# One core: the first pass of a transformer layer joined with its attention in one block, with part of the splitting of k moved into the first quad

### What is the reference?

```python
s = einsum('bhtd,bhsd->bhts', q, k)
s = s - s.mean(axis=-1)
s = s / (abs(s).mean(axis=-1) + 1e-06) * score_gain
s = where(causal, s, -1000.0)
r = maximum(s, 0.0) ** 4
att = r / (r.sum(axis=-1) + 1e-06)
y = einsum('bhts,bhsd->bhtd', att, v)
x = x + 0.5 * ffn(layernorm(x)); x = x + y @ W_proj + b_proj; x = x + 0.5 * ffn(layernorm(x))
```

### What does the change do?

The two blocks become one, so each engine goes from its part of the first pass straight on to its part of attention. The block's end is replaced by waits: TensorE waits for the constants, for x and for the last reads of the banks that attention fills first, GpSimd for the last items. The second item of v comes before the last item of q and k, and its halves are interleaved with it on TensorE. ScalarE rounds q's middle part ahead of k's high part; the subtraction, rounding and subtraction that make k's middle and low parts for batch 1 move into quad 0, behind its steps 0 and 2 (VectorE) and step 0 (ScalarE), with waits ahead of the steps that write over their arena. The three small operations of the slope move from the start of attention into the first pass.

```diff
--- before.py
+++ after.py
@@ -195,7 +195,7 @@
         m.gate_loaded = sem("gate_loaded")
         m.shared_loaded, m.experts_loaded = sem("shared_weights_loaded"), sem("expert_weights_loaded")
         m.down_loaded, m.attention_loaded = sem("down_weights_loaded"), sem("attention_weights_loaded")
-        m.operands_zeroed = sem("operands_zeroed")
+        m.operands_zeroed, m.attention_made = sem("operands_zeroed"), sem("attention_constants")
         m.parts_stored = sem("parts_stored")
         m.qk_loaded = [sem("qk_loaded0"), sem("qk_loaded1")]
         m.first_heads_loaded = sem("first_heads_loaded")
@@ -203,8 +203,8 @@
         f1_norm = layer_norm(nc, m, sem, "f1", Arena(m, NORM_AT), None, NSPAN)
         project = Project(nc, m, sem, layer_norm(nc, m, sem, "qkv", Arena(m, NORM_AT), None, NSPAN), q_dram, k_dram)
         weights = (w_attn, b_attn, w_proj, b_proj, score_gain, w_gate, w_up, w_down, sw_gate, sw_up, sw_down)
-        first_pass(nc, m, sem, First(nc, m, sem, start, f1_norm, project), lambda sp: load_weights(m, sp, *weights))
-        attention(nc, m, sem, q_dram, k_dram, att_dram, project, out)
+        first = First(nc, m, sem, start, f1_norm, project)
+        layer(nc, m, sem, first, lambda sp: load_weights(m, sp, *weights), q_dram, k_dram, att_dram, out)
 
 
 NORM_WORDS = NT * (C + 3)
...
@@ -344,6 +344,9 @@
 
     for n in range(QUARTERS):
         link(nc.gpsimd.memset(m.den[B - 1][n * HB:n * HB + N_HEAD, :], 0.0))
+
+
+ATTENTION_MADE = 4 + 2 + 1 + QUARTERS
 
 
 def span_stats(nc, m, i, stats_ready):
@@ -622,7 +625,7 @@
 
 
         ffn = lambda lo, hi: [("ffn", n) for n in range(lo, hi)]
-        self.items = ffn(0, 17) + [("qk", 0), ("qk", 1)] + ffn(17, 20) + [("v", 0), ("qk", 2), ("qk", 3), ("v", 1)]
+        self.items = ffn(0, 17) + [("qk", 0), ("qk", 1)] + ffn(17, 20) + [("v", 0), ("qk", 2), ("v", 1), ("qk", 3)]
         self.nth_item = {n: r for r, (kind, n) in enumerate(self.items) if kind == "ffn"}
 
     span_of = staticmethod(lambda n: n // HCH)
@@ -676,9 +679,9 @@
                                                m.identb[:, :])
                 last.then_inc(self.wt_ready, 1)
 
-        def item(r):
+        def gate_half(r):
             kind, n = self.items[r]
-            gate, up = self.gate_ps[r % 2], self.up_ps[r % 2]
+            gate = self.gate_ps[r % 2]
             if kind == "ffn":
                 i, c = self.span_of(n), self.chunk_of(n)
                 x = m.xnT[:, i * SPAN:(i + 1) * SPAN]
@@ -690,24 +693,37 @@
             elif kind == "qk":
                 pe.wait_ge(m.attention_loaded, 16 * ATTENTION_DMAS)
                 pe.wait_ge(project.norm.xnT_ready, n + 1)
+            else:
+                pe.wait_ge(project.norm.xnT_ready, 2 * n + 1)
             if r >= 2:
                 pe.wait_ge(self.silu_ready, r - 1)
             if kind == "ffn":
-                first = nc.tensor.matmul(gate, m.WG[:, c * P:(c + 1) * P], x, start=True, stop=True)
+                last = nc.tensor.matmul(gate, m.WG[:, c * P:(c + 1) * P], x, start=True, stop=True)
             elif kind == "qk":
-                first = project.rows("q", n, gate)
+                last = project.rows("q", n, gate)
             else:
-                first = project.values(2 * n, gate)
-            first.then_inc(self.gate_ready, 1)
+                last = project.values(2 * n, gate)
+            last.then_inc(self.gate_ready, 1)
+
+        def up_half(r):
+            kind, n = self.items[r]
+            up = self.up_ps[r % 2]
             if r >= 2:
                 pe.wait_ge(self.prod_ready, r - 1)
             if kind == "ffn":
-                second = nc.tensor.matmul(up, m.WU[:, c * P:(c + 1) * P], x, start=True, stop=True)
+                i, c = self.span_of(n), self.chunk_of(n)
+                last = nc.tensor.matmul(up, m.WU[:, c * P:(c + 1) * P], m.xnT[:, i * SPAN:(i + 1) * SPAN],
+                                        start=True, stop=True)
             elif kind == "qk":
-                second = project.rows("k", n, up)
+                last = project.rows("k", n, up)
             else:
-                second = project.values(2 * n + 1, up)
-            second.then_inc(self.up_ready, 1)
+                pe.wait_ge(project.norm.xnT_ready, 2 * n + 2)
+                last = project.values(2 * n + 1, up)
+            last.then_inc(self.up_ready, 1)
+
+        def item(r):
+            gate_half(r)
+            up_half(r)
 
         def spread_weights(n):
             i, c, k = self.span_of(n), self.chunk_of(n), self.nth_routed(n)
@@ -782,10 +798,11 @@
             down(n)
         turn_back(NSPAN - 1)
         item(23)
-        pe.wait_ge(project.norm.xnT_ready, 3)
+        gate_half(24)
         project.transpose(pe, 3, self.attention_xt_ps[3])
-        item(24)
-        item(25)
+        gate_half(25)
+        up_half(24)
+        up_half(25)
 
     def scalar(self, act):
         nc, m, s, project = self.nc, self.m, self.norm, self.project
@@ -892,35 +909,34 @@
         item(23)
         root(project.norm, 3)
         norm_last_tile(nc, m, project.norm, act, 3)
+        item(24)
         project.take(act, 3, self.attention_xt_ps[3])
-        item(24)
-        act.wait_ge(self.silu_ready, 25)
+        item(25)
+        act.wait_ge(self.silu_ready, 26)
         project.high_part(act, "q", 1)
+        project.middle_part(act, "q", 1)
         act.wait_ge(project.k_centred, 2)
         project.high_part(act, "k", 1)
-        item(25)
-        project.middle_part(act, "q", 1)
-        project.middle_part(act, "k", 1)
-
-    def gpsimd(self, pool, sem):
+
+    def gpsimd(self, pool):
         nc, project = self.nc, self.project
         self.start.gpsimd(pool)
         nc.gpsimd.memset(self.wT.bitcast(F32), 0.0).then_inc(self.wT_zeroed, 1)
 
         pool.wait_ge(self.parts_ready, 2)
-        attention_constants(nc, self.m, sem, pool)
+        attention_constants(nc, self.m, pool)
         minus = nc.gpsimd.tensor_tensor
         project.rest_part(pool, minus, "q", 0)
         project.low_part(pool, minus, "q", 0)
         project.low_part(pool, minus, "k", 0)
         pool.wait_ge(self.silu_ready, 23)
         project.v_full(minus, 0, project.v_raw).then_inc(project.v_out, 1)
+        pool.wait_ge(self.silu_ready, 25)
+        project.v_full(minus, 2, project.v_raw).then_inc(project.v_out, 1)
         project.rest_part(pool, minus, "q", 1)
         project.low_part(pool, minus, "q", 1)
-        pool.wait_ge(self.silu_ready, 26)
-        project.v_full(minus, 2, project.v_raw).then_inc(project.v_out, 1)
-
-    def vector(self, dve):
+
+    def vector(self, dve, finish):
         nc, m, s, project = self.nc, self.m, self.norm, self.project
         link = Chain(dve, self.chain)
         spans = lambda half: range(self.PER_B * half, self.PER_B * (half + 1))
@@ -1043,6 +1059,7 @@
                 weigh(later)
             if n == 9:
                 project.signs(dve, link)
+                finish.slope(dve)
             if n in (12, 13):
                 norm_vector(nc, m, project.norm, dve, n - 12)
             if n == 15:
@@ -1056,41 +1073,14 @@
         item(23)
         norm_vector(nc, m, project.norm, dve, 3)
         item(24)
-        dve.wait_ge(self.prod_ready, 25)
+        item(25)
+        dve.wait_ge(self.prod_ready, 26)
         project.centre_k(link, 1)
-        item(25)
-        project.rest_part(dve, nc.vector.tensor_tensor, "k", 1)
-        project.low_part(dve, nc.vector.tensor_tensor, "k", 1)
-
-
-def first_pass(nc, m, sem, first, load):
-
-    with nc.Block() as block:
...
-        @block.sync
-        def _(sp):
-            first.start.sync(sp)
-            load(sp)
-            first.project.store_and_load(sp)
-
-
-def attention(nc, m, sem, q_dram, k_dram, att_dram, project, out):
-
+
+
+def layer(nc, m, sem, first, load, q_dram, k_dram, att_dram, out):
+
+    start, project = first.start, first.project
     a = Arena(m)
     Q, K, masks, Vq = m.Q, m.K, m.masks, m.Vq
 
@@ -1164,6 +1154,9 @@
                 if not first_quad(q):
                     store(q)
 
+            start.sync(sp)
+            load(sp)
+            project.store_and_load(sp)
             sp.sem_inc(sums_free, 1)
             sp.wait_ge(m.qk_loaded[0], 16 * LOAD_DMAS)
             project.store(sp, 1)
@@ -1268,10 +1261,17 @@
                     if first_quad(q) and (r, g) == (0, FIRST_HEADS):
                         pe.wait_ge(m.qk_loaded[buf], 16 * LOAD_DMAS)
                     for kind in ("lower", "upper"):
+                        if first_quad(q) and (r, g, kind) == (0, 0, "upper"):
+
+                            pe.wait_ge(first.prod_ready, len(first.items))
                         fill(q, buf, r, g, kind)
                     for piece in plan(q, r)[g]:
                         add_piece(*piece)
 
+            first.tensor(pe)
+            pe.wait_ge(m.attention_made, ATTENTION_MADE)
+            pe.wait_ge(first.x_added, NSPAN)
+            pe.wait_ge(first.silu_ready, len(first.items))
```

(26 more changed lines are left out.)

### What did one profiled run look like?

The page is one execution under the profiler, slowest core; times in us unless marked ns, Lnnn a source line. Parts: engine busy times, 40 slices in busy tenths (PEclk is TensorE's granted clock), DMA queues, the critical chain, the costliest instruction groups (busy, mean ns, idle before and its releaser), DMA issues.

```text
span 464.5 us, 13512 instructions
## 1 busy us (share of the span) xinstructions
PE 408.8 (88%) x5034; PEld 189.8 (41%) x5040; DVE 380.6 (82%) x929; ACT 340.6 (73%) x609; POOL 292.8 (63%) x214
## 2 busy tenths in 40 slices
PE   2998889854899999899999999999999978999895
PEld 1333334431344444444444444444444444434342
DVE  5766565657999999999999999999999976846643
ACT  3653255834999999999999999999999724463321
POOL 3004932515989999999999999999999940020000
PEclk9999999985999999999999999999999997999999
DMA  8000001353705106114033051061003100000001
GB/s 201 9 0 1 1 1 46 95 99 102 137 5 89 41 1 105 26 31 79 19 62 67 3 98 31 3 103 25 3 9 83 38 11 0 1 1 23 23 0 47
DMA packets 18239, 19.97 MB, mean 43 GB/s; under 512 B 4904, under 2 KB 10632, under 8 KB 18184
## 3 DMA queue, kind: packets, MB, share of 16 engines
q1 hardware_dynamic: 17896, 19.18, 19.7%
q10 hardware_dynamic: 288, 0.01, 0.0%
HBM read 13.02 MB, written 6.03 MB: 41 GB/s over the span
## 4 chain that ended last, share of the span: by engine, by line
PE 35%; ACT 18%; DVE 12%; issue 10%; ACTq 1%; DVEq 0%
PE bank L1207 14%; PE bank L1244 10%; ACT bank L1340 8%; ACT arena L1350 6%; DVE arena L1310 4%; PE bank L1608 3%; PE bank L1574 3%; PE bank L1578 2%; DVE bank L1316 2%; DVE arena L1846 1%; ACT arena L1329 1%; PE bank L1514 1%; ACT arena L1354 1%; DVE arena L1853 1%; PE bank L1586 0%
## 5 line engine op out<-in xcount | busy, mean ns | idle before, releaser
L1376 POOL TENSOR_TENSOR arena<-arena 128x1024 f32<-128x1024 f32 (+1 forms) x144 | 241.0, 1706 | 17.4 <-ACT arena L1350 16.7
L1310 DVE SCALAR_TENSOR_TENSOR arena<-bank,masks 128x512 f32<-128x512 f32 x288 | 180.7, 691 | 4.3 <-PE bank L1207 4.3
L1350 ACT ACTIVATE arena<-arena 128x1024 f32<-128x1024 f32 (+1 forms) x160 | 147.8, 958 | 0.8 <-DVE arena L1310 0.2
L1207 PE MATMUL bank<-Q,K 128*32 128x512 bf16 (+3 forms) x1536 | 97.2, 332 | 21.4 <-PEq L1068 9.2
L1340 ACT ACTIVATE bank<-bank 128x1024 f32<-128x1024 f32 (+5 forms) x144 | 90.0, 625 | 6.7 <-PE bank L1207 6.2
L1207 PE MATMUL bank<-K,Q 128*32 128x512 bf16 (+3 forms) x1536 | 93.8, 330 | 0.0
L1316 DVE TENSOR_SCALAR_CACHE_REDUCE bank<-bank 128x896 f32<-128x896 f32 (+4 forms) x112 | 84.7, 789 | 0.0
L1244 PE MATMUL bank<-arena,Vq 128*32 128x512 f32 (+3 forms) x768 | 77.0, 486 | 0.0
L1207 PEld LDWEIGHTS bank<-Q,K 128*32 128x32 bf16 x1536 | 37.5, 96 | 87.7 <-issue 31.8
L1244 PE MATMUL bank<-arena,ones_rows 128*32 128x512 f32 (+3 forms) x640 | 59.4, 464 | 0.0
L1207 PEld LDWEIGHTS bank<-K,Q 128*32 128x32 bf16 x1536 | 40.1, 97 | 29.0 <-DVE arena L1310 6.2
(11 more groups left out here) (188 smaller groups left out, 477.8 us busy)
## 6 DMA issues: line engine op xcount, KB each, us to landing
Q<-q_parts SPq DMA_DIRECT2D x21, 192.0 KB
K<-k_parts SPq DMA_DIRECT2D x14, 128.0 KB
att<-arena SPq DMA_DIRECT2D x28, 64.0 KB, 1.6
q_parts<-arena SPq DMA_DIRECT2D x6, 256.0 KB, 2.9
k_parts<-arena SPq DMA_DIRECT2D x6, 256.0 KB, 2.9
K<-k_parts SPq DMA_DIRECT2D x7, 192.0 KB
K<-k_parts SPq DMA_DIRECT2D x18, 64.0 KB
X<-in_L_attn_x SPq DMA_DIRECT2D x4, 256.0 KB, 4.4
```

Source lines behind the costliest of these rows:

```text
L1207: last = nc.tensor.matmul(m.bank[j:j + 32, at + lo:at + hi], left[par][:, g, blk * P + j:blk * P + j + 32], right[par][:, g, s0:s0 + hi - ...
L1310: nc.vector.scalar_tensor_tensor(Y(r, g)[:, y0:y0 + SPAN], m.bank[:, at:at + SPAN], 0.0, mask, ALU.max, ALU.mult).then_inc(relu_done, 1)
L1350: nc.scalar.activation(z, Y(r, g)[:, tile_low(r) - off(r):T - off(r)], ACT.Square)\
L1376: nc.gpsimd.tensor_tensor(z, z, z, ALU.mult).then_inc(fourth_p, 1)
```

### How long did it take before?

| | before |
|---|---|
| time, median of 3 | 467.62 us (465.9 to 469.6) |
| profiled execution: time, span | 466.43 us, 464.5 us |
| TensorE matmul busy | 408.8 us, 88% |
| VectorE busy | 380.6 us, 82% |
| ScalarE busy | 340.6 us, 73% |
| GpSimd busy | 292.8 us, 63% |
| mean granted TensorE clock | 0.978 of full |

### What did the forecast say?

The prediction took the block's end to hold TensorE at the seam and VectorE's chain to bound quad 0; 8.0 us less 3.5 to 5.1, plus small terms, gave about 4.3 us gain: 463.3 us, range 460.5 to 466.3.

### What happened to the run time?

Faster: a run takes 1.1% less time than it did.

The changed kernel took 462.32 us, median of 9 runs (461.8 to 464.81); the kernel before took 467.73 us beside it (465.9 to 469.6). The ratio is 0.989, 95% interval 0.9869 to 0.9912. Timed a second time it gave 0.9937 (0.9907 to 0.9966). Over all 19 runs of the one and 47 of the other the means are 463.66 and 467.98 us: 4.3 us less, 0.9%.

What follows compares the result with a forecast made beforehand.

Steps and rivals of the forecast that it cites:

- within 1%: Case for the whole kernel's time: it stays within 1% of the kernel before; chance 0.51.
- faster by over 1%: Case for the whole kernel's time: over 1% less than the kernel before; chance 0.43.
- The first rectification starts 8.0 us earlier.: Start of quad 0: VectorE's first rectification, at 111.43 us before, follows k's centring at 103.41 us, 8.0 us earlier.
- The centring was held by GpSimd anyway, so k's columns may come later.: End of first pass: k's columns come about 1 us later, but GpSimd's subtraction sets the centring's end, unchanged at 103.41 us.
- 3.5 to 5.1 us come back inside quad 0,: Quad 0, VectorE: k's two subtractions cost 1.23 and 2.30 us, plus up to 1.6 us from GpSimd working beside them.
- 0.3 us of the block's end and VectorE's short first waits come on top.: Seam and start of quad 0: these add to the 2.9 to 4.5 us gain, bringing it to about 4.3 us.
- A lead at the seam reaches the end.: From quad 0 to the end: VectorE and ScalarE are nearly always busy in later quads, so a lead should last.
- The sum.: Whole kernel: 8.0 less 3.5 to 5.1 us, a gain of 2.9 to 4.5, about 4.3 with the small terms.
- The rival that GpSimd would hold VectorE's subtractions by several us each: Quad 0: GpSimd's earlier multiplications delay VectorE and ScalarE, seam returns over 8 us, kernel 469 us; no separate chance given.

### Why was the prediction right?

The forecast was 463.3 us, a gain of about 4.3, with "within 1%" slightly ahead of "faster by over 1%". The first timing gave 462.32 us, and the mean of all runs is 4.3 us below the kernel before. The main cause is the one that was named: the end of the first block held attention back behind work that only batch 1 needs, and without it VectorE begins quad 0 earlier and keeps the lead. With everything else of the change kept and only the two blocks restored, the kernel took 468.03 us, ratio 0.9981 to the kernel before, against 0.989 and, timed again, 0.9937. In the traces the seam, counted from a small VectorE operation ahead of it that all kernels have to ScalarE's first copy of the sums, was 99.5 us before and 93.9 after the change, and 97.3 with the two blocks restored: 3.3 of the 5.5 us. Of the other 2.2, 0.95 is no work of the change (see the first point), and what is left, some 1.2 us, goes to the moved splitting of k and the new order of v.

- **The first rectification starts 8.0 us earlier.** On the span's axis it starts 7.6 us earlier (111.43 and 103.80). Counted from that operation, it starts 9.0 us earlier (56.32 us behind it before, 47.28 after). 0.95 of that is not a mechanism of the change: in the profile before, two matmuls for q ran at half the rate (two in 2.04 us instead of 1.10), at a granted clock of 0.50 between 96.0 and 98.4 us, and the splitting stood behind them. With v put last again, TensorE's order of before, they ran at the full rate all the same, at a clock of 1.00. Without that the term is 8.1 us.
- **The centring was held by GpSimd anyway, so k's columns may come later.** Right. The new order brings them 0.9 us later than the old one does in the same kernel. In the second profile of the changed kernel they came 1.4 us later than in the first, and the centring ended at the same time. With GpSimd's subtractions for q cut to 8 columns the centring's first operation fell from 1.54 to 0.16 us and the first rectification came 1.4 us earlier; the seam fell by 2.2 us.
- **3.5 to 5.1 us come back inside quad 0,** as the two subtractions move onto VectorE's path. Measured 2.27 and 1.88, together 4.15 us. 4.00 of it is on the chain of waits; the rest overlaps the operations beside it.
- **0.3 us of the block's end and VectorE's short first waits come on top.** The 0.3 us is counted twice: the first rectification of before already stands behind the block's end, so the 8.0 us hold it. The waits are real. From the first rectification to VectorE's hand-over to ScalarE it was 13.77 us before and 17.24 after, 3.47 more and not 4.00: 0.35 us is one wait that VectorE had behind TensorE, which had restarted at a granted clock of 0.50 after 9.2 idle us. The last 0.2 us lie in pairs of operations that follow one another a little closer after the change; what sets that was not looked into.
- **A lead at the seam reaches the end.** It does, on the span's axis: 4.16 us at VectorE's hand-over to ScalarE in quad 0, 4.11 at the first copy of the sums, 4.13 at the last. (The evidence named for it, VectorE busy 39.95 of 40.40 us "in a later quad", is right as a share, but the stretch is longer than a quad, which takes 31.97 us.) With k's subtractions cut, 1.9 us more lead at the first copy was 1.9 us at the last.
- **The sum.** The seam gave 5.5 us, or 4.6 without the half-speed matmuls. In the profiles the start of the kernel took back 1.2 to 1.4 us, which I did not forecast: TensorE's matmuls came to their shorter duration later. That the means meet the forecast gain of 4.3 us to 0.1 us is in part luck: by their medians the two timings gave 5.4 and 2.4 us, and in the profiles the 0.95 us of half-rate matmuls and the late start were both unforeseen and nearly cancel. What the prediction left out is TensorE's clock, whose changes fall in other places in each profile and move the time by as much as the terms of the sum. The rival that GpSimd would hold VectorE's subtractions by several us each was right in kind, not in size: the first was held by 1.0 us, by GpSimd's own subtraction for q, and the second by 0.65 us, by a multiplication, measured against the 1.23 us that one takes alone.

Moving k's subtractions into quad 0 is the smaller part: with them ahead of attention in the joined block the kernel took 464.94 us, with the seam 1.7 us longer, because VectorE then stood still for 1.12 us twice, waiting for ScalarE's roundings, while its second subtraction took 0.65 us less. Putting v ahead of the last q and k is worth 0.9 us of seam, and not where it was looked for: with v last the first rectification is only 0.17 us later, but k's second subtraction takes 2.81 instead of 1.88 us, since GpSimd's later addition for v packs its multiplications closer (this is read from the trace; no run isolates it). In the time neither stands apart: with v last the kernel took 463.99 us, and the ratios of the two, 0.9935 and 0.9929, are as that of the changed kernel timed again, 0.9937.

How much of the time's difference between the first and the second timing of the same kernel (0.989 and 0.9937) is clock and how much anything else is open: only one execution of each is traced, in the second timing the fastest. Why all seven profiles of kernels with the new code are 1.2 to 2.3 us late at that small operation, and that of before is not, was not settled either; TensorE's instructions there are the same, and with a single profile of the kernel before it may be chance. The latest of them, with GpSimd's subtractions for q cut, shows a further fall of the granted clock, 0.83 between 40 and 50 us.

### What carries over to other kernels?

The end of a block is a wait of every engine for the slowest; look at which work stands last in it, and who needs that work. When it is moved behind the seam, it is paid nearly in full on the engine that sets the pace there (4.00 us of 4.15 here), and what is saved is only the idle time that it used to cause. Price an operation of VectorE that reads two tensors in SBUF with what GpSimd does beside it, and not by its size alone. Where differences are under 1%, compare marks inside the traces too: the two timings of one kernel here were 3 us apart in their medians.

### What did the runs show of the hardware?

- VectorE's operations with two inputs in SBUF stood still while GpSimd ran one: 128x1 took 1.54 us, and 0.16 with GpSimd free; 128x8 took 1.21 and 1.16 us; 128x1024 took 1.88 to 2.81 us, and 1.23 with GpSimd free. A one-input operation on 128x1024 was held too, 2.59 instead of 0.75 us. The rectifications, which read PSUM and a mask, kept their 1.27 to 1.29 us a pair throughout. It holds in the other direction: GpSimd's copy of v took 1.40 us behind VectorE's subtraction and 0.40 without. The Trainium skill, in "SBUF — State Buffer", section "SBUF: two separate sides", says that the pair of ports that the two share is "an exclusive lock, not a bandwidth split", and names VectorE's operations with two SBUF inputs or in a 2-port mode; the traces agree.
- Matmul pairs of one form took 1.02 or 1.92 us in the same place of unchanged code, which made 1.3 of the 1.4 us of lateness ahead of the seam. The granted clock of the profile reads 1.00 in both. Where it reads 0.50, from 96.0 to 98.4 us in the kernel before (the lower of its two levels, 1.2 GHz), a pair took 2.04 us, and 1.10 where it reads 1.00. The Trainium skill, in "TensorE: Matmul & The Clock Gate", section "What's actually happening", says that the gate's timing does not start with the kernel, so that the change of rate falls in other places from run to run. The places differ from trace to trace here, which fits that; none here shows the cause.
